# Expert feed-forward with the inner values computed turned: weights stationary, streamed from DRAM for each tile

### Which function is being tuned?

```python
probs = softmax(flat @ router_w.T)                     # flat: 6250 x 256, 8 experts
topk_probs, topk_idx = top_k(probs, 2)                 # gates: normalised, zero elsewhere
h1 = einsum('nc,ehc->neh', flat, w1)                   # w1, w3: 8 x 682 x 256
h3 = einsum('nc,ehc->neh', flat, w3)
h = silu(h1) * h3
y = einsum('neh,ech->nec', h, w2)                      # w2: 8 x 256 x 682
x = x + einsum('ne,nec->nc', gates, y)
```

### Which lines change?

- `up` and `turn_h` go. `hidden` computes the inner values turned: 128 weight columns are stationary and the tile's 128 turned nodes are moving, for five full chunks of 128 inner units in each half, into `ps_h1` and `ps_h3`. What comes out is already laid out as `down` wants it.
- The last 64 units (618 to 681) of both halves share one stationary operand of 128 columns (`tails`); units 618 to 639 are thus computed twice, and the rows of w2 for them are zero in the tail chunk. `down` now reads 128 rows in every chunk.
- `w13` no longer stays in SBUF: each tile loads its expert's 1408 columns for both halves of the contraction from DRAM into one of three buffers. `w2s` is loaded during the routing instead, with its tail chunk zeroed first.
- ScalarE applies silu to the main chunks and, after the second half, to the tail; VectorE multiplies. Both write `ht` directly, so the copies of turned values from PSUM go.
- The scratch store of each half of w13 is two DMAs, main and tail columns.

```diff
-W13 = 2 * HID
+TAIL = P // 2
+TAIL_AT = HID - TAIL
+FULL = HCH - 1
+W13 = 2 * (FULL * P + TAIL)
...
-                                act.dma_start(w13_t[e, :, :, m * HID:(m + 1) * HID], w_new[:, 0:KC * HID].rearrange("p (k h) -> p k h", k=KC)).then_inc(new_out, 16)
+                                new = w_new[:, 0:KC * HID].rearrange("p (k h) -> p k h", k=KC)
+                                at, tail_at = (1 - m) * FULL * P, 2 * FULL * P + (1 - m) * TAIL
+                                act.dma_start(w13_t[e, :, :, at:at + FULL * P], new[:, :, 0:FULL * P]).then_inc(new_out, 16)
+                                act.dma_start(w13_t[e, :, :, tail_at:tail_at + TAIL], new[:, :, TAIL_AT:HID]).then_inc(new_out, 16)
...
-        w13 = sb(ctx, "w13", [P, EXPERTS, KC * W13])
+        w2s = sb(ctx, "w2s", [P, EXPERTS, HCH * DIM])
+        w2s_in = sem("w2s_in", lasting=True)
...
-                        act.dma_start(w13[:, e, :], w13_t[e].rearrange("p k n -> p (k n)")).then_inc(w13_in, 16)
+                        act.dma_start(w2s[:, e, 0:FULL * DIM], w2_t[e, :, 0:FULL, :].rearrange("p k n -> p (k n)")).then_inc(w2s_in, 16)
+                        act.dma_start(w2s[TAIL - HLAST:TAIL, e, FULL * DIM:HCH * DIM], w2_t[e, TAIL - HLAST:TAIL, FULL, :]).then_inc(w2s_in, 16)
 
                     root(0)
+                    act.wait_ge(tail_zero, 1)
                     load_weights(0)
...
+                    dve.memset(w2s[:, :, FULL * DIM:HCH * DIM], 0.0).then_inc(tail_zero, 1)
...
-        xs, xt, hs, ht, yo = take(RW, UT), take(KC * P, UT), take(HID, UT), take(HCH * P, UT), take(DIM, UT)
-        HCUT = HCH // 2
+        xs, xt, ht, yo = take(RW, UT), take(KC * P, UT), take(HCH * P, UT), take(DIM, UT)
         with ExitStack() as st:
-            w2s = sb(st, "w2s", [P, EXPERTS, HCH * DIM])
+            w13 = [sb(st, f"w13_{v}", [P, KC * W13]) for v in range(UT)]
...
-                        if k == UT - 1:
-                            for e in range(EXPERTS):
-                                sp.dma_start(w2s[:, e, :], w2_t[e].rearrange("p k n -> p (k n)")).then_inc(w2s_in, 16)
+                        e = sp.value_load(tile_expert[0:1, k:k + 1], min_val=0, max_val=EXPERTS - 1)
+                        if k >= UT:
+                            sp.wait_ge(h3_ps, k - UT + 1)
+                        sp.dma_start(w13[k % UT][:, :], w13_t[ds(e, 1), :, :, :].rearrange("a p k n -> (a p) (k n)")).then_inc(w13_in[k % UT], 16)
...
-                        for n in range(2):
-                            last = act.activation(hs[v][:, n * HALF:(n + 1) * HALF], ps_h[n][:, 0:HALF], ACT.Silu)
-                        last.then_inc(silu_ok, 1)
-                        first_tile = isinstance(i, int) and i == 0 and v == 0
-                        last_tile = isinstance(i, int) and k == TILES - 1
-                        y_copy = None if first_tile else finish(i, v)
+                        after(act, y_ps, k - UT + 1)
+                        act.activation(ht[v][:, 0:4 * P], ps_h1[:, 0:4 * P], ACT.Silu)
+                        act.activation(ht[v][:, 4 * P:FULL * P], ps_h1[:, 4 * P:FULL * P], ACT.Silu).then_inc(silu_ok, 1)
                         if not last_tile:
                             copy_xt(*((i, v + 1) if v + 1 < UT else (i + 1, 0)))
-                        if y_copy:
-                            y_copy()
+                        if not first_tile:
+                            scale_y(*((i, v - 1) if v else (i - 1, UT - 1)))
+                        act.wait_ge(h3_ps, k + 1)
+                        act.activation(ht[v][0:TAIL, FULL * P:HCH * P], ps_tail[TAIL:P, 0:P], ACT.Silu).then_inc(silu_ok, 1)
...
-                        dve.wait_ge(silu_ok, k + 1)
+                        dve.wait_ge(silu_ok, 2 * k + 2)
                         dve.wait_ge(h3_ps, k + 1)
-                        for n in range(2):
-                            cols = hs[v][:, n * HALF:(n + 1) * HALF]
-                            last = dve.tensor_tensor(cols, cols, ps_h[2 + n][:, 0:HALF], ALU.mult)
-                        last.then_inc(h_ok, 1)
-
+                        dve.tensor_tensor(ht[v][:, 0:4 * P], ht[v][:, 0:4 * P], ps_h3[:, 0:4 * P], ALU.mult)
+                        dve.tensor_tensor(ht[v][:, 4 * P:FULL * P], ht[v][:, 4 * P:FULL * P], ps_h3[:, 4 * P:FULL * P], ALU.mult)
+                        tail = ht[v][0:TAIL, FULL * P:HCH * P]
+                        dve.tensor_tensor(tail, tail, ps_tail[0:TAIL, 0:P], ALU.mult).then_inc(h_ok, 1)
...
-                    def up(e, v, m, done):
-
-                        for half in range(2):
+                    def hidden(v, to_ps, first_col):
+
+                        for c in range(FULL):
                             for k in range(KC):
-                                at = k * W13 + m * HID + half * HALF
-                                last = pe.matmul(ps_h[2 * m + half][:, 0:HALF], xt[v][:, k * P:(k + 1) * P],
-                                                 flat(w13[:, ds(e, 1), at:at + HALF]), start=(k == 0), stop=(k == KC - 1))
-                        last.then_inc(done, 1)
-
-                    def turn_h(v):
-                        for c in range(HCH):
-                            w = min(P, HID - c * P)
-                            last = pe.transpose(ps_g[0:w, ht_at(c):ht_at(c) + P], hs[v][:, c * P:c * P + w], ident[:, :])
-                        last.then_inc(ht_ps, 1)
+                                at = k * W13 + first_col + c * P
+                                last = pe.matmul(to_ps[:, c * P:(c + 1) * P], w13[v][:, at:at + P], xt[v][:, k * P:(k + 1) * P],
+                                                 start=(k == 0), stop=(k == KC - 1))
+                        return last
+
+                    def tails(v):
+
+                        for k in range(KC):
+                            both = w13[v][:, (k + 1) * W13 - P:(k + 1) * W13]
+                            last = pe.matmul(ps_tail[:, 0:P], both, xt[v][:, k * P:(k + 1) * P], start=(k == 0), stop=(k == KC - 1))
+                        return last
 
                     def down(e, v):
                         for c in range(HCH):
-                            w = min(P, HID - c * P)
-                            last = pe.matmul(ps_y[:, 0:DIM], ht[v][0:w, c * P:(c + 1) * P],
-                                             flat(w2s[0:w, ds(e, 1), c * DIM:(c + 1) * DIM]), start=(c == 0), stop=(c == HCH - 1))
+                            last = pe.matmul(ps_y[:, 0:DIM], ht[v][:, c * P:(c + 1) * P],
+                                             flat(w2s[:, ds(e, 1), c * DIM:(c + 1) * DIM]), start=(c == 0), stop=(c == HCH - 1))
                         last.then_inc(y_ps, 1)
 
                     def expert(k):
                         k = i * UT + v
                         first_tile = isinstance(i, int) and k == 0
                         last_tile = isinstance(i, int) and k == TILES - 1
-                        e = expert(k)
+                        pe.wait_ge(w13_in[v], i * 16 + 16)
                         pe.wait_ge(xt_sb, k + 1)
 
-                        after(pe, silu_ok, k)
-                        up(e, v, 0, h1_ps)
+                        after(pe, silu_ok, 2 * k - 1)
+                        hidden(v, ps_h1, FULL * P).then_inc(h1_ps, 1)
                         u = (v - 1) % UT
-                        if not first_tile:
-                            pe.wait_ge(h_ok, k)
-
-                            after(pe, ht_a, k - 1)
-                            after(pe, ht_d, k - 1)
-                            turn_h(u)
                         if not last_tile:
                             turn(*((i, v + 1) if v + 1 < UT else (i + 1, 0)))
-                        up(e, v, 1, h3_ps)
                         if not first_tile:
                             e_before = expert(k - 1)
-                            pe.wait_ge(ht_a, k)
-                            pe.wait_ge(ht_d, k)
+                            pe.wait_ge(h_ok, k)
                             after(pe, y_sb, k - 1)
-                            if isinstance(i, int) and k == 1:
-                                pe.wait_ge(w2s_in, 16 * EXPERTS)
                             down(e_before, u)
+                        hidden(v, ps_h3, 0)
+                        tails(v).then_inc(h3_ps, 1)
 
                     turn(0, 0)
                     tiles_in_turn(pe, tile)
                     k = TILES
+                    e_last = expert(k - 1)
                     pe.wait_ge(h_ok, k)
-                    pe.wait_ge(ht_a, k - 1)
-                    pe.wait_ge(ht_d, k - 1)
-                    turn_h((k - 1) % UT)
-                    e_last = expert(k - 1)
-                    pe.wait_ge(ht_a, k)
-                    pe.wait_ge(ht_d, k)
                     pe.wait_ge(y_sb, k - 1)
                     down(e_last, (k - 1) % UT)
 
```

(67 more changed lines are left out.)

### What does the profiler show before the change?

One profiled execution on the slowest core, in us unless ns is written; L12 is line 12 of the kernel. 1 busy time (PEld: TensorE's weight loads), 2 busy tenths in 40 slices (PEclk: granted clock), 3 DMA queues, 4 the chain that ended last, 5 costly groups with the idle time before them and its releaser, 6 DMA issues. The chain is left out here.

```text
span 3453.9 us, 58394 instructions
## 1 busy us (share of the span) xinstructions
PE 2775.0 (80%) x12566; PEld 2160.5 (63%) x12567; DVE 1944.6 (56%) x5345; ACT 1657.0 (48%) x3724; POOL 1896.5 (55%) x1977
## 2 busy tenths in 40 slices
PE   4628788887877888878788887866449999999998
PEld 2317666666666666666666666655437777777776
DVE  5726777777777776777767777748712222222221
ACT  4716666666665666665666656543212222222221
POOL 2337777777777777777777777742721111111111
PEclk8857888888888888898888888876569999999999
DMA  9936666666666666655555555585632211212111
GB/s 277 315 94 193 182 182 174 173 180 183 175 175 182 180 166 180 164 149 149 148 149 147 154 149 149 136 83 178 229 134 32 32 30 30 31 31 32 29 29 20
DMA packets 310107, 468.59 MB, mean 136 GB/s; under 512 B 163397, under 2 KB 231760, under 8 KB 306810
## 3 DMA queue, kind: packets, MB, share of 16 engines
q0 software_dynamic: 104608, 304.79, 34.8%
q1 hardware_dynamic: 183002, 115.36, 12.2%
q10 hardware_dynamic: 22224, 45.46, 4.2%
HBM read 385.82 MB, written 80.53 MB: 135 GB/s over the span
## 5 line engine op out<-in xcount | busy, mean ns | idle before, releaser
L805 POOL DMA_INDIRECT rows<-table,idx x1664 | 1574.4, 946 | 542.9 <-issue 465.2
L856 PE MATMUL ps_acc<-rows,hot 128*128 128x264 f32 x3328 | 1108.4, 464 | 88.5 <-DVE acc L1211 48.4
L856 PEld LDWEIGHTS ps_acc<-rows,hot 128*128 128x128 f32 x3328 | 677.5, 226 | 185.9 <-issue 95.5
L841 PEld LDWEIGHTS ps_term<-er,hot_t 128*128 128x128 f32 x3328 | 572.1, 226 | 263.1 <-issue 205.8
L841 PE MATMUL ps_term<-er,hot_t 128*128 x3328 | 539.9, 291 | 136.0 <-ACT hot_t L991 101.2
L1644 POOL DMA_INDIRECT out_dram<-acc,to x105 | 161.7, 1540 | 754.5 <-ACT acc L1661 737.9
L1197 DVE TENSOR_TENSOR rows<-rows,ps_p 128x512 f32<-128x512 f32 x832 | 566.2, 681 | 6.2 <-ACT ps_p L1013 0.7
L1002 ACT ACTIVATE hot<-iota_row,neg_rel 128x128 f32<-128x128 f32 x1664 | 546.9, 389 | 34.8 <-issue 18.5
L1733 PE MATMUL ps_h<-w,acc 128*128 x1680 | 531.6, 459 | 0.5 <-ACT acc L1652 0.5
L1211 DVE TENSOR_TENSOR acc<-acc,ps_acc 128x264 f32 x832 | 354.9, 427 | 218.7 <-issue 95.9
L1733 PEld LDWEIGHTS ps_h<-w,acc 128*128 128x128 f32 x1680 | 304.5, 191 | 159.7 <-issue 38.4
(11 more groups left out here) (264 smaller groups left out, 2916.3 us busy)
## 6 DMA issues: line engine op xcount, KB each, us to landing
rows<-table,idx POOLq DMA_INDIRECT x1664
dst_row<-rel_d SPq DMA_DIRECT2D x52, 512.0 KB, 4.4
rec<-rec_d SPq DMA_DIRECT2D x832, 24.0 KB
rec_d<-acc POOLq DMA_DIRECT2D x16, 1050.0 KB, 8.0
acc<-slots_x SPq DMA_DIRECT2D x105, 130.0 KB, 2.1
acc<-in_edge_attr_dram SPq DMA_DIRECT2D x16, 700.0 KB
w_t<-w_new ACTq DMA_DIRECT2D x16, 682.0 KB
w<-w_t ACTq DMA_DIRECT2D x8, 1364.0 KB, 8.0
```

What stands on the lines that cost most here:

```text
L805: pool.indirect_dma_start(rows[:, in_ring(k) + j, :], None, table, bass.IndirectOffsetOnAxis(ap=idx[w][:, t:t + 1], axis=0)).then_inc(gath ...
L841: last = pe.matmul(ps_term[s % 2][:, t * HT:(t + 1) * HT], hot_t[s % 2][:, t, :], flat(er[:, ds(b, 1), :]), start=False, stop=(t == QT - 1))
L856: last = pe.matmul(ps_acc[(k1 - 1) % SUM_BANKS][:, 0:PW], hot[m // QI % 2][:, m % QI * G + j, :], rows[:, in_ring(i * (2 * NI) + at) + j, ...
```

### What were the times without the change?

| | |
|---|---|
| time, median of 3 runs | 3455.17 us (3450.7 to 3456.86) |
| span of the profiled execution (its own time as the trace has it) | 3453.9 us |
| PE busy, share of the span | 2775.0 us, 80% |
| PEld busy | 2160.5 us, 63% |
| DVE busy | 1944.6 us, 56% |
| ACT busy | 1657.0 us, 48% |
| POOL busy | 1896.5 us, 55% |

### What happened to the run time?

Faster: a run takes 2.3% less time than it did.

The kernel after takes 3377.54 us (median of 4 runs, 3375.38 to 3378.02) against 3456.02 us for the kernel before beside it: a ratio of 0.9773, 95% interval 0.976 to 0.9787. That is 78.5 us less, faster, inside the predicted range and 12.5 us under the predicted 3390.

The account below looks back on a forecast made before the run. TensorE alone was taken to pace the expert stage: 4.97 us of passes, 0.22 of transposes and 2.6 of down passes make 7.79 us a tile instead of 8.44, 68 us less over 105 tiles; predicted 3390 us, range 3347 to 3466.

Parts of the forecast that it names:

- 0.27 us of this on the down passes: Expert stage: the twelve down passes, 2.87 us, should fall to about 2.6 us once the 42-row product becomes 128 rows.
- its 4.70 us for the up passes: Expert stage of the kernel before: 16 up passes of 341 columns take 4.70 us a tile, replaced by 44 of 128.
- 0.113 us a pass and 4.97 us: Expert stage: 44 passes of 128 columns, each with its own overlapping weight load, at 0.113 us, 4.97 us a tile.
- The strongest case for slower: Expert-stage passes: load and stream overlap only in part, 0.135 us a pass, 8.76 us a tile, about 3489 us; slower 0.21.
- no steady wait: Expert-stage weight streaming: 1.44 MB a tile at 185 GB/s, three buffers leaving a load about two tiles, never steadily holding TensorE.
- the exposed first load (some 5 us): Start of the expert stage: the first weight load is not hidden and costs some 5 us.
- the wait for the weights of the down product, w2s, that goes (3.7 us): Start of the expert stage: the kernel before waits 3.7 us for w2s, and the change removes that.
- 7.79 forecast: Expert-stage time per tile: 4.97 + 0.22 + 2.6 = 7.79 us, 0.65 us less per tile, 68 us over 105 tiles.

### Why was the prediction right, and what it sized wrong?

The main cause: in the expert stage TensorE's passes (a matmul in fp32 is two of them) are the whole time of a tile, here called the period, and the change shortened a tile from 8.44 to 7.72 us, 0.72 us on 105 tiles, or some 76 of the measured 78.5 us. It did so in two ways of about equal size.

- **All operands of the down product have 128 rows: 0.38 us a tile.** Before, the last chunk had 42 rows, weight loading idled 0.33 us ahead of it and 0.33 us behind it, and that cost 0.28 us in the down passes and 0.10 us in the eight passes behind them. With the padding alone in the kernel before, the period was 8.06 us and the kernel took 3412.03 us against 3453.84, 41.8 us less. With the last chunk cut to 64 rows in the kernel after, 0.39 us of the period and 36.8 us came back. The prediction put 0.27 us of this on the down passes and named the row count, though only the idle time behind the 42-row product. The 0.10 us behind them stayed hidden in its 4.70 us for the up passes, so the parts were drawn differently, but the sum was not hurt.
- **Inner values computed turned: 0.34 us a tile.** Six transposes at 0.109 us go (0.65 us), and the inner values take 4.91 us against 4.60 us (two runs of eight passes at 2.30, without the idle time), 0.31 us more. The prediction said 0.113 us a pass and 4.97 us; it was 0.1116 and 4.91.
- **What the shared tail is worth.** With the tails (the last 64 inner units of the two halves) computed by two products the kernel took 3420.66 us, 43.1 us more than the kernel after. Its period of 8.17 us is longer than the 8.06 us of the kernel before with mere padding. Turning the computation pays here only because the last units of both halves fit in one stationary operand.
- **Load and stream overlap.** The strongest case for slower was a pass at 0.135 us, with load and stream overlapping only in part. With half of the moving columns a pass still took 0.109 us, so the stream does not set the pace, and the full stream adds under 0.003 us to it. At half clock it is the same: 20 passes took 4.16 us with 64 moving columns and 4.43 us with 128, and in the routing stage of the kernel before eight passes with 8 moving columns took 1.72 us, so a pass cost 0.21 to 0.22 us whatever it streamed. What sets the pace is then the weight load, or another cost of a pass that grows as the clock falls; every one of these passes loads 128 stationary columns, so which of the two is not shown. The Trainium skill, "TensorE: Matmul & The Clock Gate", section "LDWEIGHTS (loading the stationary operand)", puts a load at the number of columns over 1.2 in ns, 107 ns for 128 columns, whatever the rows. The pace of 0.109 us at full clock agrees; the records of loads are longer, as they overlap (20 of them in 2.31 us), but those of 64 and of 128 rows are nearly alike (184 and 190 ns on average).
- **Weight streaming is off the path.** The prediction expected no steady wait with 185 GB/s of weights and three buffers. A load of 1408 KB landed in 6.3 us against a period of 7.72 us, the stage moved 221 GB/s at a DMA share of 0.70, and from 2600 us on TensorE waited for no weights. The twelve down passes took 2.59 us beside that traffic and 2.59 us without it, in the padded kernel before. It was not free for others, which the prediction did not look at: a scatter of GpSimd to the output rows landed in 6.9 us instead of 3.8, and each waited 6.2 us for the one before it and took 1.54 us itself, a chain of 7.7 us beside a period of 7.72. TensorE did not wait for it, nor did it with half of the moving columns, at a period of 7.68 us; whether a still shorter period would meet it was not tried.
- **The start was mis-sized.** The prediction set the exposed first load (some 5 us) about even against the wait for the weights of the down product, w2s, that goes (3.7 us). The waits were about even: 4.19 us for the first load, against 3.69 us for w2s and 0.55 us for the first turned nodes. What the prediction left out is TensorE's clock. The wait for w2s had been followed by 9.9 us almost all at half speed, work that took 2.87 + 2.40 = 5.27 us at full speed; with the first passes of the stage, half speed cost the kernel before some 7.7 us. The kernel after paid some 2.5 us, most of it in its first 20 passes (4.43 us instead of 2.23). The difference is the 5 us that start and end together gave beside the shorter periods (the stage from its first transposes to the end became 80.4 us shorter, 104 periods of 0.7236 us are 75.3), of which a stage that began 2.0 us later took some back. The size of this term is not steady: in the padded kernel before, a wait of 3.90 us for w2s was followed by only 5.3 us at half speed. With the 0.07 us a tile between 7.79 forecast and 7.72 measured, 7 us in all, and the 3 us by which 3390 was rounded up from the sum of 3387, this is about the 12.5 us by which the prediction was high. All three errors lie on the same side, so none hid another.

### What carries over to other kernels?

Where TensorE bounds a stage, look for products with fewer rows than their neighbours: here padding 42 rows to 128 with zeros cost nothing in passes and gave 41.8 us for three lines. In fp32, swapping which operand is stationary trades transposes for narrower passes, and a pass cost the same at 64 and at 128 moving columns (0.109 and 0.112 us), so count passes, and share one stationary operand between remainders. Read headroom from the weight-load row (70% before, 96% after), since the matmul row says 100% either way.

### What did the runs show of the hardware that was not expected?

- A change of the operand's row count, 128 to 42 or 64 and back, idled the weight loads for 0.33 us each way and lengthened the period by 0.38 to 0.39 us for the pair, at 42 and at 64 rows alike. The Trainium skill, "TensorEngine Tiling (Array Packing)", section "Tiling Modes", says that changing the tiling mode drains TensorE; a chunk of 42 or 64 rows among chunks of 128 behaved like that here, with no tiling meant. That the idle time is such a drain no run shows; the runs show its size and that the row count brings it. The transpose of before whose stationary operand has 42 columns but 128 rows showed no such idle time: six transposes in 0.65 us.
- TensorE's granted clock at the start of the stage. In the kernel before it was 0.50 from 2544 to 2551 us and 1.00 from 2556 to 2559 us, and 0.50 again from 2562.6 to 2571.5 us, for the passes behind the wait of 3.69 us for w2s. Over longer stretches (the columns are busy us of PE, PEld, DVE, ACT and POOL with instruction counts, granted clock, DMA share and GB/s):

```profile
2544.00:2556.00 12.00, 11.21 (x32) 7.08 (x33) 1.34 (x5) 2.86 (x6) 0.00 (x0) 0.69 0.93 355
2556.00:2572.50 16.50, 12.80 (x35) 8.10 (x34) 1.86 (x7) 1.79 (x5) 1.60 (x1) 0.69 0.43 159
2572.50:2600.00 27.50, 27.50 (x122) 19.60 (x121) 6.56 (x26) 7.21 (x19) 4.64 (x3) 1.00 0.22 33
```

  In the kernel after it was 0.50, the 1.2 GHz level, from 2546 to 2556 us and 1.00, the 2.4 GHz level, from 2556 us on. With half of the moving columns it was 0.51 from 2540 to 2566 us and 1.00 behind that: a stage that began 4.75 us earlier, had a period 0.04 us shorter, and was no faster in all.
